# Second attention in products of rounded parts, and two reorderings in the first

**Profile.** One profiled execution on the slowest core, in us unless ns is written; L12 is line 12 of the kernel. 1 busy time (PEld: TensorE's weight loads), 2 busy tenths in 40 slices (PEclk: granted clock), 3 DMA queues, 4 the chain that ended last, 5 costly groups with the idle time before them and its releaser, 6 DMA issues.

```text
span 1390.4 us, 24056 instructions
## 1 busy us (share of the span) xinstructions
PE 1274.8 (92%) x7916; PEld 1070.2 (77%) x7917; DVE 827.1 (59%) x2516; ACT 618.1 (44%) x1394; POOL 401.1 (29%) x321
## 2 busy tenths in 40 slices
PE   7989888878999999999998999999973699999996
PEld 4567545768999999999995566666662599999995
DVE  4357478676787767666554277768668433333332
ACT  3532254236777877777862333222210323332231
POOL 1000000012665655655643011111001233333332
PEclk9989999778999999999999999999996799999998
DMA  7001300024544544544654100000005666565650
GB/s 254 0 1 61 124 1 1 31 95 123 132 111 125 131 108 130 134 122 110 166 121 123 75 16 31 31 31 30 31 16 184 229 186 188 168 175 181 186 156 7
DMA packets 84213, 143.45 MB, mean 103 GB/s; under 512 B 13648, under 2 KB 69568, under 8 KB 77984
## 3 DMA queue, kind: packets, MB, share of 16 engines
q1 hardware_dynamic: 63328, 115.95, 24.4%
q0 software_dynamic: 20800, 26.44, 10.8%
HBM read 112.79 MB, written 30.49 MB: 103 GB/s over the span
## 4 chain that ended last, share of the span: by engine, by line
PE 70%; issue 23%; DVE 3%; ACT 2%; POOL 1%; DMA 1%; POOLq 0%; DVEq 0%; SPq 0%; ACTq 0%
PE bank L1969 13%; PE bank L1916 13%; PE bank L2164 10%; PE bank L2187 10%; PE bank L2025 6%; PE bank L2119 2%; PE bank L2034 2%; PE bank L2041 2%; PE bank L2029 2%; PE bank L2123 2%; PE bank L1899 1%; PE bank L1907 1%; PE bank L2085 1%; PE bank L2125 1%; PE bank L2095 1%
## 5 line engine op out<-in xcount | busy, mean ns | idle before, releaser
L598 POOL TENSOR_TENSOR rstd<-var_eps,half 128x4 f32<-128x4 f32 x48 | 57.2, 1192 | 559.8 <-DVE var_eps L1032 559.8
L660 POOL DMA_INDIRECT acc_dram<-y_out,put_tok x80 | 140.7, 1758 | 167.1 <-DVE y_out L1346 155.5
L1389 DVE TENSOR_TENSOR hid_lo<-hid,hid_hi 128x258 fp32r<-128x258 f32 (+1 forms) x256 | 109.1, 426 | 130.9 <-ACT hid L858 128.9
L940 ACT ACTIVATE o_midT<-bank,o_b 128x128 f32<-128x128 f32 x312 | 85.2, 381 | 202.8 <-DVE o_b L1641 189.4
L854 ACT ACTIVATE hid_hi<-bank,b_now 128x258 fp32r<-128x258 f32 (+1 forms) x256 | 123.4, 482 | 91.6 <-PE bank L1969 88.4
L1969 PE MATMUL bank<-pT_hi,w_hi 128*128 128x256 f32 (+1 forms) x512 | 150.8, 295 | 4.7 <-DVE pT_lo L1318 2.6
L1916 PE MATMUL bank<-hid_hi,w_hi 128*128 128x256 f32 (+1 forms) x512 | 147.5, 288 | 0.0
L2164 PE MATMUL bank<-oT,w_now 128*128 128x128 f32 x1248 | 147.4, 277 | 0.0
L1969 PE MATMUL bank<-pT_hi,w_lo 128*128 128x256 f32 (+1 forms) x512 | 146.0, 285 | 0.0
L1969 PE MATMUL bank<-pT_lo,w_hi 128*128 128x256 f32 (+1 forms) x512 | 145.5, 284 | 0.0
L1916 PE MATMUL bank<-hid_lo,w_hi 128*128 128x256 f32 (+1 forms) x512 | 144.8, 283 | 0.0
(11 more groups left out here) (297 smaller groups left out, 2537.2 us busy)
## 6 DMA issues: line engine op xcount, KB each, us to landing
w_now<-ew_in SPq DMA_DIRECT2D x39, 1024.0 KB, 6.3
w_raw<-L_ffn_w_in SPq DMA_DIRECT2D x32, 1024.0 KB, 5.3
e_w<-ew_in SPq DMA_DIRECT2D x8, 1024.0 KB, 10.0
feat_dram<-feat_n SPq DMA_DIRECT2D x8, 514.0 KB, 3.4
norm_dram<-xn SPq DMA_DIRECT2D x8, 512.0 KB, 3.0
acc_dram<-X SPq DMA_DIRECT2D x8, 512.0 KB, 4.0
y_dram<-X SPq DMA_DIRECT2D x8, 512.0 KB, 2.9
X<-L_attn_x_in SPq DMA_DIRECT2D x1, 2048.0 KB, 17.3
```

The costliest lines, as they stand in the source:

```text
L660: nc.gpsimd.indirect_dma_start(out=acc_dram, out_offset=rows_at(put_tok, q, j), in_=y_out[0:n, q % 2, j], in_offset=None, bounds_check=B * ...
L940: nc.scalar.activation(o_midT[:, u, m], bank[1 + m // 2][:, (m % 2) * P:(m % 2 + 1) * P], ACT.Relu, bias=o_b1[:, u, m:m + 1]).then_inc(o_m ...
L1389: nc.vector.tensor_tensor(hid_lo[:, m, 0:n], hid[:, m % 4, 0:n], hid_hi[:, m, 0:n].bitcast(f32), ALU.subtract).then_inc(hid_lo_made, 1)
```

**Timings so far.**

| what | value |
|---|---|
| median of 3 runs | 1389.05 us (1387.17 to 1393.97) |
| the profiled execution's own time | 1392.13 us |
| its span in the profile | 1390.4 us |
| TensorE busy | 1274.8 us (92%) |
| VectorE busy | 827.1 us (59%) |
| ScalarE busy | 618.1 us (44%) |
| GpSimd busy | 401.1 us (29%) |
| chain of waits, share of TensorE | 70% (23% issue, 3% VectorE, 2% ScalarE) |

**Computes.**

```python
x = L0_attn_x                                    # (2, 2048, 256)
# layer 0: modulated linear attention with 16 heads, then 8 experts, each taking its
# top 513 tokens of a batch: gelu(tokens @ w1 + b1) @ w2 + b2, scaled and scatter-added
...
mod = (_silu(L1_c) @ L1_wmod).reshape(L1_c.shape[0], 6, 1, -1)
h = _layernorm(x, axis=-1) * (1 + ca) + sa
# _L1_attn_ref(h):
q = gelu(h @ W1q + b1q) @ W2q + b2q; k, v in the same way     # all weights 256x256
scores = jnp.einsum('bid,bjd->bij', q, k) / scale * mask      # causal, no softmax
out = jnp.einsum('bij,bjd->bid', scores, v)
out = layernorm(out) * ln_w + ln_b
x = x + ga * out
h = _layernorm(x, axis=-1) * (1 + cb) + sb
# _L1_ffn_ref(h): each token goes through the one expert with the highest h @ centroids.T
x = x + gb * _L1_ffn_ref(h, ...)
```

**Modification.**

- The first and second layer of the query, key and value MLPs of the second attention become three fp32r products each (upper x upper, upper x lower, lower x upper), with lower parts of the activations and weights.
- ScalarE writes the modulated input and each GELU output twice, rounded to fp32r and in float32. GpSimd subtracts the two for the input (`lower_x`), VectorE for the six GELU outputs of a group (`lower_mid`). The additions and products over whole groups (`add_features`, `add_ln_bias`) remain on VectorE.
- The parts of the weights are made in the last expert run of layer 0.
- The new tiles share space with later buffers, so four loads of the last experts' second weights move to step 7.
- First attention: in batch 1 the next round of the search comes ahead of a layer norm's sums on VectorE; two of the modulation rows of layer 1 are made earlier in batch 0.

```diff
+        l1p = ExitStack()
+        a_w1_hi, a_w2_hi = sb("a_w1_hi", [P, 3, K, C], f32r, on=l1p), sb("a_w2_hi", [P, 3, K, C], f32r, on=l1p)
+        aT_hi, aT_lo = sb("aT_hi", [P, K, GN], f32r, on=l1p), sb("aT_lo", [P, K, GN], f32r, on=l1p)
+        mid_lo = sb("mid_lo", [P, 3, K, GN], f32r, on=l1p)
+        a_w1_lo, a_w2_lo = sb("a_w1_lo", [P, 3, K, C], f32r, on=l1p), sb("a_w2_lo", [P, 3, K, C], f32r, on=l1p)
+        mid = sb("mid", [P, 6, GN], on=l1p)
+        l1p.close()
...
-        midT = sb("midT", [P, 3, K, GN], on=l1a)
+        mid_hi = sb("mid_hi", [P, 3, K, GN], f32r, on=l1a)
...
+        MID_BANK = (2, 3, 0, 1, 2, 3)
+        MID_LO = M * RUNS
...
                 sp.wait_ge(scattered[u], F0_ROWS[u])
             x_again(3)
             sp.wait_ge(f_made, PV * VISITS)
-            for e in range(EARLY):
-                sp.dma_start(e_w2[:, e], d['ew2'][:, e]).then_inc(ew2_in, 16)
 
             def store_base(g):
                 sp.wait_ge(fg_step, 2 * g)
...
             def store_step(g, u=None):
                 if isinstance(g, int) and g == 0:
                     return
+                if isinstance(g, int) and g == G - 1:
+                    sp.wait_ge(k2_ready, K * G)
+                    late_w2(range(EARLY))
...
 
 
         ROWS_AT = (1, 2)
-        ROW_BANK = (((0, 1), (0, 1)), ((2, 3), (4, 5)))
+        ROW_BANK = (((0, 1), (0, 1)), ((0, 1), (4, 5)))
 
 
 
...
+            def lower_x(g):
+                for k in range(K):
+                    pool.wait_ge(aT_made, 2 * (K * g + k + 1))
+                    nc.gpsimd.tensor_tensor(aT_lo[:, k], aT[:, k], aT_hi[:, k].bitcast(f32), ALU.subtract).then_inc(aT_lo_made, 1)
+
             reciprocal_root(pool, NL0 + 1)
+            lower_x(0)
...
+                n_x, n_next, n_f, n_out = norms(g)
+                for n in (n_x, n_next, n_f):
                     if n is not None:
                         reciprocal_root(pool, n + 1)
+                if n_next is not None:
+                    lower_x(g + 2)
+                if not last:
+                    reciprocal_root(pool, n_out + 1)
 
...
+                    copy_rows(1, 0)
+                if b == 0:
                     act.wait_ge(mod_step, 4)
                 for s in range(SLOTS):
                     if 1 <= s <= TB:
                     if b and s in W1_AT:
                         round_weights(0, 0, W1_AT.index(s))
                 if b == 0:
-                    for a in range(B):
-                        copy_rows(1, a)
+                    copy_rows(1, 1)
                     act.wait_ge(modp_ready, 3)
                     cols = bank[7][:, 0:4 * K * B].rearrange("p (s w k b) -> p s w (k b)", s=2, w=2, k=K)
                     to = mod_col[:, 1].rearrange("p (s w) k b -> p s w (k b)", w=2)
...
+                            if m in (0, 5) and r and not more:
+                                if m == 0:
+                                    act.wait_ge(a_in, 16 * 11)
+                                to, src = ((a_w1_hi, a_w1), (a_w2_hi, a_w2))[m // 5]
+                                nc.scalar.activation(to[:], src[:], ACT.Copy).then_inc(w_hi_made, 1)
...
-                        nc.scalar.activation(midT[:, a, m], bank[2 + n % 2][:], ACT.Gelu, bias=a_bias[:, a, m:m + 1]).then_inc(mid_made, 1)
+                        for to in (mid_hi[:, a, m], mid[:, n]):
+                            nc.scalar.activation(to, bank[MID_BANK[n]][:], ACT.Gelu, bias=a_bias[:, a, m:m + 1]).then_inc(mid_made, 1)
...
-                    nc.scalar.activation(aT[:, k], bank[k][:], ACT.Identity, scale=mod_col[:, 1, 1, k, bass.ds(b, 1)],
-                                         bias=mod_col[:, 1, 0, k, bass.ds(b, 1)]).then_inc(aT_made, 1)
+                    for to in (aT_hi, aT):
+                        nc.scalar.activation(to[:, k], bank[k][:], ACT.Identity, scale=mod_col[:, 1, 1, k, bass.ds(b, 1)],
+                                             bias=mod_col[:, 1, 0, k, bass.ds(b, 1)]).then_inc(aT_made, 1)
 
...
                             take_digit(0, h, bank[5][:, C + P:C + P + 3])
+                            next_round(0, h)
 
                         if i < GB - 1 and c == 0:
                             if b == 0 and i < 2:
                             ln_stats(tiles_of(g + 1), n + i + 1)
                         if b == 0 and i == GB - 1 and c == 1:
                             copy_columns(0, 2, 4, 1, bank[0])
-                        if b:
-                            next_round(0, h)
                         dve.wait_ge(exp_made, K * g + c + 1)
 
...
+                            if m in (2, 7) and r and not more:
+                                dve.wait_ge(w_hi_made, 4 * VISITS + m // 7 + 1)
+                                to, src, hi = ((a_w1_lo, a_w1, a_w1_hi), (a_w2_lo, a_w2, a_w2_hi))[m // 7]
+                                nc.vector.tensor_tensor(to[:], src[:], hi[:].bitcast(f32), ALU.subtract).then_inc(w_lo_made, 1)
...
+            def lower_mid(g, pieces):
+                for n in pieces:
+                    a, m = n // K, n % K
+                    dve.wait_ge(mid_made, 12 * g + 2 * n + 2)
+                    nc.vector.tensor_tensor(mid_lo[:, a, m], mid[:, n], mid_hi[:, a, m].bitcast(f32), ALU.subtract).then_inc(hid_lo_made, 1)
+
...
+            lower_mid(0, range(6))
             v_done(0, 0)
...
+                if isinstance(g, int) and g == 0:
+                    lower_mid(1, range(2))
                 if n_x is not None and not alone:
                     ln_stats(tiles_of(h), n_x)
+                    if ahead:
+                        lower_mid(g + 1, (2,))
                     features()
+                elif ahead:
+                    lower_mid(g + 1, (2,))
+                if ahead:
+                    lower_mid(g + 1, (3,))
                 if n_next is not None:
                     if isinstance(g, int) and g < 2:
                         dve.wait_ge(x_back[2 + g], 16)
                 if n_x is not None and not alone and not last:
                     add_features()
                 if ahead:
+                    lower_mid(g + 1, (4, 5))
                     v_done(g + 1, 1 - u)
                 if n_next is not None:
                     ln_apply(tiles_of(g + 2), xa_tiles, n_next, before=(aT_ready, K * (g + 2)))
...
                 ln_stats(from_bank, n_out)
+                more = not (isinstance(g, int) and g > G - 3)
+                if more:
+                    lower_mid(g + 2, (0,))
                 scaled_norm(from_bank, out_tiles, g // GB, 0, tiles_of(g), tiles_of(g), n_out, 2 * g, (fg_step, 2 * g), (lnb_added, g + 1))
+                if more:
+                    lower_mid(g + 2, (1,))
...
+                if b == 0:
+                    pe.wait_ge(mod_loaded[2], 16)
+                    pe.wait_ge(c_wide_ready, 2)
+                    pe.wait_ge(mod_step, 4)
+                    rows(1, 0, 0)
                 turn_k(g, 1)
+                if b == 0:
+                    rows(1, 0, 1)
                 add_kx(g, 1, u, True)
...
-                    if b == 0 and s == SLOTS - 4:
+                    if b == 0 and s == SLOTS - 3:
                         pe.wait_ge(x1_made, TB)
-                        pe.wait_ge(mod_loaded[2], 16)
-                        pe.wait_ge(c_wide_ready, 2)
-                    if b == 0 and s in (SLOTS - 4, SLOTS - 3):
                         for h in range(2):
-                            rows(1, s - (SLOTS - 4), h)
+                            rows(1, 1, h)
...
-                pe.wait_ge(aT_made, K * (g + 1))
+                pe.wait_ge(aT_lo_made, K * (g + 1))
                 for a in range(3):
                     for m in range(K):
                         i = 2 * a + m
-                        if i >= 2:
-                            pe.wait_ge(mid_made, 6 * g + i - 1)
+                        if i >= 4:
+                            pe.wait_ge(mid_made, 12 * g + 2 * (i - 3))
                         for k in range(K):
-                            last = nc.tensor.matmul(bank[2 + i % 2][:], a_w1[:, a, k, m * P:(m + 1) * P], aT[:, k], start=k == 0, stop=k == K - 1)
+                            for n, (w, x) in enumerate(((a_w1_hi, aT_hi), (a_w1_hi, aT_lo), (a_w1_lo, aT_hi))):
+                                last = nc.tensor.matmul(bank[MID_BANK[i]][:], w[:, a, k, m * P:(m + 1) * P], x[:, k], start=k == 0 and n == 0, stop=k == K - 1 and n == 2)
                         last.then_inc(mid_ready, 1)
+
+                def second_layer(a, m):
+                    for k in range(K):
+                        for n, (w, x) in enumerate(((a_w2_hi, mid_hi), (a_w2_hi, mid_lo), (a_w2_lo, mid_hi))):
+                            last = nc.tensor.matmul(bank[m][:], w[:, a, k, m * P:(m + 1) * P], x[:, a, k], start=k == 0 and n == 0, stop=k == K - 1 and n == 2)
+                    return last
+
+                pe.wait_ge(mid_made, 12 * g + 8)
+                pe.wait_ge(hid_lo_made, MID_LO + 6 * g + 2)
                 for m in range(K):
```

(27 more changed lines are left out.)

**Forecast.** It took TensorE as the chain before, then the value product's wait for VectorE's subtractions in each full group. Terms +26, +3, -6, +5, +2 and -5 sum to +25 us, shaded to +21: 1410 us, range 1385 to 1429.

**Outcome.** Run time went up by 3.6%.

The change made the kernel slower. The median went from 1389.22 to 1439.55 us; the ratio is 1.0365, 95% interval 1.0343 to 1.0387. The profiled execution of after has a span of 1439.2 us.

A forecast was written before the change was run, and what follows sets the result against it.

The forecast's parts named there:

- TensorE's own time falls: Second attention: a group's projections fall from 20.6 to about 17 us on TensorE alone, with three products of rounded parts.
- The value product waits for VectorE until 20.1 us into a group: Second attention: six VectorE subtractions, 3.7 us, precede the bias addition; the value product, at 13.7 us before, starts 6.4 later.
- The value and key product give back 0.6 us each: Second attention, each full group: the value product and the key product each become 0.6 us shorter.
- The slow clock adds 0 to 2 us a group: Second attention: TensorE stands still some 9 us per full group, so slower products add 0 to 2 us each, +5 total.
- A full group grows by 5.2 us: Second attention: the later value start less what value and key give back; five such steps, +26 us.
- The sixth step grows by 3 us: Second attention, sixth step: it lacks one set of statistics, so it grows by only 3 us.
- The stage's first two projections gain 3 us each: Start of the second attention: little VectorE work lies over them, so each gains about 3 us, -6 in all.
- the weights' rounding (+2): Last expert run: rounding the weights there adds 2 us.
- the first attention (-5): First attention: the reordered search and modulation rows save 5 us.
- Shading the sum from +25 to +21: Whole kernel: the summed change of +25 us was lowered to +21 for the forecast.
- The other side: Second attention: VectorE absorbs subtractions in later waits, TensorE saves about 4 us in eight groups, 1356 us; faster: chance 0.20.

**Why the prediction was right in direction and wrong in size.**

The forecast was 1410 us with a range of 1385 to 1429; the kernel took 1439.55.

The main cause of the loss is that TensorE waits for VectorE in the middle of each group's projections. The change gives VectorE six subtractions of 128x512 per group. In VectorE's order the last four stand among and behind layer-norm statistics, features and additions over the whole group. The value products, which need the last two, began 13.7 us into a group and now begin 20.8 us in; TensorE stood still for 58.7 us in six such waits, and the products behind each wait started at 1.2 GHz. With VectorE's subtractions left out, and with them the lower part of the GELU values, but every product of the change kept, the kernel took 1374.05 us, 65.5 us less than the changed one and 1% less than the kernel before. The loss was taken apart further. With the same subtractions moved to the head of VectorE's step it took 1411.68 us: their place costs 27.9 us. With TensorE also kept at work, by products that nothing reads, ahead of the wait that remained, it took 1397.22 us: standing still cost another 14.5 us through the clock. The last 23 us, down to 1374.05, remain with the subtractions at that place. By an estimate, 48 of them at 0.61 us from one to the next are 29 us of VectorE; whether a better order would hide part of that is not shown.

By place, of the 29.5 us between forecast and result 13.8 lie in the five full steps (+44.8, where the forecast had +26 and +5 for the clock), 3.4 in the sixth (+6.4 against +3), 4.3 in the stage's first two projections (-1.7 against -6), 2.6 ahead of the stage (-0.4 against -3), and 4 in the shading of the sum; the rest is between spans and medians. By step of the forecast, the largest single miss is the term of the slow clock, set at 5 us where the trace of the changed kernel shows 14. VectorE's stand where the loop over pairs of steps goes back to its start, 5.2 us, had no term at all.

Point by point:

- **TensorE's own time falls.** Forecast: projections of a group fall from 20.6 to about 17 us of products. Right. 36 products of 512 columns in the first layer start every 0.227 us, so three take 0.68 us against 0.86 in float32; 8.2 + 2.7 + 2.9 + 2.8 = 16.6 us at full clock. The Trainium skill, page "FP8 and Floating Point Precision", section "TensorE Precision Notes", gives true FP32 as four passes; 0.86 us against 0.227 for 512 columns, a ratio of 3.8, agrees. The forecast called the float32 product two-pass; the trace shows it in two records of 0.43 us, and its time was taken from the trace. The rows sum to 20.63 us, where the forecast has 20.65, which changes nothing.
- **The value product waits for VectorE until 20.1 us into a group, +6.4 us.** Right within 0.7 us: it was 20.8 us, +7.1. The subtractions took 0.69 us singly and started 0.61 us apart. The mechanism held, and the run with them moved showed that their place caused the wait.
- **The value and key product give back 0.6 us each.** Wrong for the value. In the six groups it took 4.5 to 5.5 us, in one undisturbed step 5.0 and so 1.6 more than before. 15 to all 24 of its products, in that step 20, ran at 1.2 GHz. The key took 2.8 us against 3.45, as forecast.
- **The slow clock adds 0 to 2 us a group, taken as 5 us in all.** This is the term that was sized too low. In an undisturbed step the slow value products alone cost 2.1 us (5.0 against 2.9 at full clock); read so in every group it is 11 us over the five full steps and 14 over all six. Products that only keep TensorE at work made the changed kernel 9.5 us faster (7.7 us in the traces of these five steps), though they did not close the wait in the step behind the loop's return. After the wait of 9.57 us the granted clock was at its lower level for 4.4 us. The Trainium skill, page "TensorE: Matmul & The Clock Gate", section "HAM oscillation — how this bites in real kernels", describes this for a kernel that waits for a DMA in every turn of its loop: each turn's products start cold. Here the wait is for VectorE; the products at 0.21 us behind it agree.
- **A full group grows by 5.2 us, five of them by 26.** This step failed: they grew by 44.8. One undisturbed step of each, 36.63 us (840.58 to 877.21 us before) against 45.20 (892.46 to 937.66 after), adds up: value products 7.1 later, 1.6 longer, key 0.7 shorter, and 0.6 more from the key's end to the next group. The last is about what GpSimd's subtractions cost a step: without them it took 0.1 to 1.0 us less. The forecast did not have this term. Two of the five steps before took 38.32 us and not 36.63, which makes the sum smaller by 3.4 us; the loop's return makes it larger by 5.2.
- **The return of the loop over pairs of steps.** Not in the forecast. VectorE stood for 3.2 us there before, and the step was no longer than others, since TensorE bounded it. Now VectorE is on the chain; it stands for 4.5 us and this step takes 50.38 us, 5.2 over its neighbours. No run removes the loop, so that this stand makes the 5.2 us is read from the traces.
- **The sixth step grows by 3 us.** It grew by 6.4: the value products began 18.4 us in, 4.7 later, and took 5.5 us at the lower clock instead of 3.45.
- **The stage's first two projections gain 3 us each.** They lost 0.7 and gained 2.4 us. The first projection waits 3.56 us for GpSimd's lower part, and the next group's input passes four writes of ScalarE and a subtraction (769.35 to 770.62 in the chain) before TensorE can begin. Up to the first full step, with the weights' rounding (+2) and the first attention (-5), 9 us were to be gained; 2.1 were. With its two reorderings alone the kernel before gained 2.7 us, where 5 were forecast.
- **Shading the sum from +25 to +21** had no row behind it and pointed the wrong way.
- **The other side:** that VectorE would take in the subtractions in its later waits, for 1356 us. It did not: those waits are for TensorE's router products and state and come after the value product that needs the lower parts.

**What to carry to other kernels.**

When a faster form of one engine's work needs an extra product of another engine, ask at which instruction of that engine's order it is ready, not whether that engine has idle time: here VectorE was busy for 112 of 150 us before, and the loss was still 50 us. Put such a piece at the first place where its input is there; here the last input was ready about 10 us before it was used, and moving the four subtractions forward gave back 28 of the 50 us. A new wait of TensorE can cost more than its length: behind waits of 4.4 us and more the products of this stage started at half clock, behind waits of up to 1.5 us they did not. And what an engine loses unseen at a loop's return shows up once it is on the chain.

**What the runs showed of the hardware.**

- The length of the slow stretch did not follow the length of the wait. Behind a wait of 9.57 us the clock was low for 4.4 us, behind one of 14.06 us and one of 7.13 us for about 5.7 us, and behind one of 4.83 us for some 13 us. Nearly equal waits differ too: behind 9.08, 9.33 and 9.57 us 15, all 24 and 20 of the value products were slow. In all but the wait of 4.83 us dense products of rounded parts follow, there mostly short float32 ones; whether that makes the difference was not tried.
- A slow stretch need not begin at the wait. With the subtractions moved forward, the value products behind a wait of 3.46 us ran at full clock for 0.9 us and then at half clock for 3.4 us. In the kernel before, the clock fell in two of the five full steps with no wait of over 0.5 us ahead of it, behind the short router products: four products took 1.91 us instead of 1.03, and these steps were 1.7 us longer.
- Adding 216 products that nothing reads made a kernel 9.5 us faster, and adding 84 made another one 14.5 us faster.
- A GpSimd subtraction of 128x512 took 1.27 us, and a VectorE instruction beside it 1.41 instead of 0.41 us.
